# Slot tables of a two-expert routing: comparisons in 16 bit against constant tables

**Profiler page.** How to read it: one execution, slowest core, us unless ns; L and a number is a source line. 1 busy time by engine, 2 the same in 40 slices (tenths; PEclk the granted TensorE clock), 3 DMA queues, 4 the chain that set the end, 5 groups by cost and what they waited for, 6 DMA issues and landing times.

```text
span 365.5 us, 11622 instructions
## 1 busy us (share of the span) xinstructions
PE 329.2 (90%) x4083; PEld 285.0 (78%) x4086; DVE 229.4 (63%) x707; ACT 176.2 (48%) x503; POOL 163.7 (45%) x219
## 2 busy tenths in 40 slices
PE   0877899999999899989798789999999999999985
PEld 0556677878999778767575479999999999999944
DVE  4758877783113689989889568766664444444414
ACT  1536466467465664566658523333334444444401
POOL 9130674010000787612302554455558888884320
PEclk9999999999999999999969989999999999999999
DMA  7990113101660111011036299887788989981038
GB/s 224 348 321 23 39 53 108 42 2 47 194 175 29 39 38 39 9 61 60 3 117 218 72 291 387 233 270 230 241 255 272 284 262 289 299 265 40 19 87 282
DMA packets 36665, 57.25 MB, mean 157 GB/s; under 512 B 4320, under 2 KB 15904, under 8 KB 36608
## 3 DMA queue, kind: packets, MB, share of 16 engines
q1 hardware_dynamic: 31840, 46.14, 40.3%
q0 software_dynamic: 4192, 9.31, 8.1%
q10 hardware_dynamic: 576, 1.05, 0.9%
HBM read 46.59 MB, written 9.90 MB: 155 GB/s over the span
## 4 chain that ended last, share of the span: by engine, by line
PE 69%; DVE 13%; issue 5%; DMA 5%; ACT 5%; POOL 1%; SPq 1%; ACTq 0%; DVEq 0%; POOLq 0%
PE bank L1308 18%; PE bank L1290 9%; PE bank L1317 4%; PE bank L1014 4%; PE bank L1094 4%; PE bank L1080 4%; PE bank L987 3%; DVE rmax L1533 2%; PE bank L1037 2%; DMA xn<-y_rows 2%; DMA cb<-in_cb 2%; DVE shared L1537 2%; PE bank L1263 2%; PE bank L1002 2%; DVE rden L1737 1%
## 5 line engine op out<-in xcount | busy, mean ns | idle before, releaser
L1308 PE MATMUL bank<-kf,shared 128*128 128x128 f32 x624 | 77.2, 278 | 0.0
L1308 PEld LDWEIGHTS bank<-kf,shared 128*128 128x128 f32 x624 | 74.6, 195 | 0.4
L549 POOL DMA_INDIRECT y_rows<-rows,to x39 | 39.9, 1023 | 39.2 <-DVE rows L1790 35.9
L841 ACT ACTIVATE we<-bank,bcol 128x128 f32<-128x128 f32 x78 | 24.6, 363 | 55.5 <-PE bank L1308 55.5
L1782 DVE SCALAR_TENSOR_TENSOR we<-bank,bcol,we 128x128 f32<-128x128 f32 x78 | 23.7, 346 | 41.5 <-ACT we L841 41.5
L543 POOL DMA_INDIRECT rows<-xn_rows,from x39 | 38.3, 982 | 18.6 <-issue 10.1
L1290 PE MATMUL bank<-xtT,shared 128*128 128x128 f32 x312 | 41.4, 276 | 0.8 <-ACT xtT L809 0.5
L1290 PEld LDWEIGHTS bank<-xtT,shared 128*128 128x128 f32 x312 | 38.0, 192 | 1.4 <-ACT xtT L809 0.7
L1533 DVE TENSOR_REDUCE rmax<-bank 128x8 f32<-128x512 f32 (+2 forms) x48 | 30.1, 628 | 13.3 <-PE bank L987 10.4
L826 ACT ACTIVATE kexp<-bank,bcol 128x128 f32<-128x128 f32 x78 | 24.5, 363 | 28.9 <-PE bank L1290 26.9
L463 POOL TENSOR_TENSOR shared<-gkgv,cf 64x128 f32<-64x128 f32 x8 | 3.2, 401 | 77.8 <-ACT gkgv L642 77.7
(11 more groups left out here) (257 smaller groups left out, 662.5 us busy)
## 6 DMA issues: line engine op xcount, KB each, us to landing
shared<-in_w1s SPq DMA_DIRECT2D x39, 512.0 KB, 4.5
shared<-in_w1s SPq DMA_DIRECT2D x39, 256.0 KB, 4.3
we<-in_we SPq DMA_DIRECT2D x8, 514.0 KB, 3.7
xn_rows<-xn SPq DMA_DIRECT2D x8, 256.0 KB, 2.4
x<-in_x SPq DMA_DIRECT2D x4, 256.0 KB, 3.6
xs_rows<-kf POOLq DMA_DIRECT2D x4, 256.0 KB, 7.9
y_rows<-kf POOLq DMA_DIRECT2D x4, 256.0 KB, 10.5
w1s<-in_w1s SPq DMA_DIRECT2D x2, 512.0 KB, 15.3
```

Source lines behind the costliest of these rows:

```text
L549: pool.indirect_dma_start(out=y1_rows, in_=ysb[:, i % 4, :], in_offset=None, out_offset=bass.IndirectOffsetOnAxis(ap=to1[:, i:i + 1].bitca ...
L841: last = act.activation(sil2[:, (k - 1) % 2, a, :], bank[(1, 3)[(k - 1) % 2]][:, P * a:P * a + P], ACT.Silu, bias=bias(e, 4 + a))
L1308: mm = pe.matmul(bank[(1, 3)[(k - 1) % 2]][:, P * f:P * f + P], wglb[:, (k - 1) % NWB, a, P * f:P * f + P], zT2[:, (k - 1) % 2, a, :], sta ...
```

**Starting point.**

| | us |
|---|---|
| median of 3 runs (365.66 to 368.62) | 368.42 |
| profiled execution, its own time | 367.29 |
| its span | 365.5 |
| PE busy (90%) | 329.2 |
| DVE busy (63%) | 229.4 |
| ACT busy (48%) | 176.2 |
| POOL busy (45%) | 163.7 |
| matmuls of L1308, 624 of them | 77.2 |

**Reference program.**

```python
gout = x @ Wgate + bgate
topv, topi = jax.lax.top_k(gout, K)            # K = 2
topw = jax.nn.softmax(topv, axis=-1)
combine = jnp.sum(jax.nn.one_hot(topi, E) * topw[..., None], axis=-2)
...
y = jnp.einsum('bsef,efh->bseh', o, W3) + b3
return jnp.einsum('bse,bseh->bsh', combine, y)
```

**Change tried.** The one-hot tables get a new layout with the 32 columns innermost, and are made in 16 bit against tables of constants that GpSimd fills during layer 0 (`rows_of_lo`, `rows_of_hi`). `is_lo` is made by two instructions instead of 32, and TensorE waits twice instead of 32 times. The column's number plus one is now multiplied into `held` and not into `is_lo`. The sums are decoded in two steps without the reciprocal.

```diff
-        is_lo = sb("is_lo", [P, 2 * T, P], BF16)
-        held = sb("held", [P, 2 * T, 2, J1], BF16)
+        is_lo = sb("is_lo", [P, P, 2 * T], BF16)
+        held, in_column = sb("held", [P, 2, J1, 2 * T], BF16), sb("in_column", [P, J1, 2 * T], BF16)
+    b["row"] = np.broadcast_to(n + 1, (P, 2 * T))
+        slot, lo, hi = sb("slot", [P, 2, T]), sb("lo", [P, 2, T], BF16), sb("hi", [P, 2, T], BF16)
+        rows_of_lo, rows_of_hi = sb("rows_of_lo", [P, P, 2 * T], BF16), sb("rows_of_hi", [P, J1, 2 * T], BF16)
...
+                if n == FFN0_AFTER:
+                    pool.wait_ge(s_cb, 16)
+                    pool.tensor_copy(rows_of_lo[:], cbf("iota", P).unsqueeze(2).broadcast_to([P, P, 2 * T])).then_inc(s_tables, 1)
+                    pool.tensor_copy(rows_of_hi[:], cbf("iota", J1).unsqueeze(2).broadcast_to([P, J1, 2 * T])).then_inc(s_tables, 1)
...
-            act.activation(held[:, :, 1, :], held[:, :, 0, :], ACT.Copy, scale=c("part", 1)).then_inc(s_ids, 1)
+            act.activation(held[:, 1], in_column[:], ACT.Copy, scale=c("part", 1)).then_inc(s_ids, 1)
...
                 for i in range(2 * T):
-                    pe.wait_ge(s_islo, i + 1)
-                    mm = pe.matmul(inverse_bank[:, 0:2 * J1], is_lo[:, i, :], held[:, i, :, :], start=(i == 0), stop=(i == 2 * T - 1))
+                    if i % T == 0:
+                        pe.wait_ge(s_islo, i // T + 1)
+                    mm = pe.matmul(inverse_bank[:, 0:2 * J1], is_lo[:, :, i], held[:, :, :, i], start=(i == 0), stop=(i == 2 * T - 1))
                 mm.then_inc(s_inv, 1)
...
-                tt(held[:, :, 0, :], c("iota_j", width).unsqueeze(1).broadcast_to(shape), hi_n[:, 0:n].unsqueeze(2).broadcast_to(shape), ALU.is_equal)
+                dve.wait_ge(s_tables, 2)
+                tt(in_column[:], rows_of_hi[:], hi_n.unsqueeze(1).broadcast_to(shape), ALU.is_equal)
                 dve.sem_inc(s_dveset, 1)
+                own.mark(dve.tensor_tensor(held[:, 0], in_column[:], cbf("row", n).unsqueeze(1).broadcast_to(shape), ALU.mult))
...
-                for i in range(2 * T):
-                    dve.tensor_scalar(is_lo[:, i, :], cbf("iota", P), lo_n[:, i:i + 1], float(i + 1), ALU.is_equal, ALU.mult).then_inc(s_islo, 1)
+                for k in range(2):
+                    rows = slice(T * k, T * k + T)
+                    dve.tensor_tensor(is_lo[:, :, rows], rows_of_lo[:, :, rows], lo_n[:, rows].unsqueeze(1).broadcast_to([P, P, T]), ALU.is_equal).then_inc(s_islo, 1)
...
-                ts(once[:], bank[4][:, 0:J1], 1.0, ALU.max)
-                own(dve.reciprocal(share[:], once[:]))
-                stt(share[:], bank[4][:, J1:2 * J1], 1.0 / P, share[:], ALU.add, ALU.mult)
-                stt(from1[:], share[:], float(2 * T), once[:], ALU.mult, ALU.add)
+                own(dve.tensor_copy(number[:], bank[4][:, 0:J1]))
+                stt(from1[:], bank[4][:, J1:2 * J1], float(2 * T), number[:], ALU.mult, ALU.add)
                 dve.sem_inc(s_route, 1)
-                ts(rocc[:], bank[4][:, 0:J1], 1.0, ALU.is_ge)
+                stt(ra[:], bank[4][:, J1:2 * J1], float(2 * T), number[:], ALU.mult, ALU.add)
+                ts(rocc[:], number[:], 1.0, ALU.is_ge)
...
-                stt(ra[:], share[:], float(2 * T), once[:], ALU.mult, ALU.add)
```

More of the change, by code:

```diff
@@ L80 @@
 at = 0
-for name, width in (("ident", 128), ("heads", 128), ("heads_hgd", 128), ("mine", 4), ("mine_u", 2), ("gk_head", 8), ("rep8", 8), ("rep4", 4), ("rep2", 2), ("later", 64), ("head", P // 8), ("iota_e", 8), ("iota_j", J1),
+for name, width in (("ident", 128), ("heads", 128), ("heads_hgd", 128), ("mine", 4), ("mine_u", 2), ("gk_head", 8), ("rep8", 8), ("rep4", 4), ("rep2", 2), ("later", 64), ("head", P // 8), ("iota_e", 8),
                     ("trash0", J0), ("trash1", J1), ("reset", 128), ("thresholds", 16), ("thresholds_one", E), ("row_high", 1), ("row_low", T), ("part", 1)):
@@ L88 @@
 at = 0
-for name, width in (("before", 128), ("not_after", 128), ("ones", 128), ("iota", 128), ("spread", 128), ("local", 512), ("first", 512)):
+for name, width in (("before", 128), ("not_after", 128), ("ones", 128), ("iota", 128), ("spread", 128), ("local", 512), ("first", 512), ("row", 2 * T)):
     CB[name] = at
@@ L109, in constants @@
     f["iota_e"] = np.broadcast_to(np.arange(E), (P, E))
-    f["iota_j"] = np.broadcast_to(np.arange(J1), (P, J1))
     f["trash0"] = N + P * np.arange(J0)[None] + p[:, None]
@@ L211, in program @@
             sb("r_" + n, [P, T]) for n in ("m1", "m2", "id1", "id2", "esum", "gate", "keep", "w1c", "w2c", "e21", "own_pos"))
-        slot, lo, hi = sb("slot", [P, 2, T]), sb("lo", [P, 2, T]), sb("hi", [P, 2, T])
+        slot, lo, hi = sb("slot", [P, 2, T]), sb("lo", [P, 2, T], BF16), sb("hi", [P, 2, T], BF16)
+        rows_of_lo, rows_of_hi = sb("rows_of_lo", [P, P, 2 * T], BF16), sb("rows_of_hi", [P, J1, 2 * T], BF16)
         slot_i, lo_i, hi_i = sb("slot_i", [P, 2, T], I32), sb("lo_i", [P, 2, T], I32), sb("hi_i", [P, 2, T], I32)
-        is_lo = sb("is_lo", [P, 2 * T, P], BF16)
-        held = sb("held", [P, 2 * T, 2, J1], BF16)
+        is_lo = sb("is_lo", [P, P, 2 * T], BF16)
+        held, in_column = sb("held", [P, 2, J1, 2 * T], BF16), sb("in_column", [P, J1, 2 * T], BF16)
         cnt, tiles, tiles_end, base = (sb("e_" + n, [P, E]) for n in ("cnt", "tiles", "end", "base"))
@@ L220, in program @@
         te_f, te = sb("te_f", [P, 1]), sb("te", [P, 1], I32)
-        once, share = sb("once", [P, J1]), sb("share", [P, J1])
+        number = sb("number", [P, J1])
         neg_bq = sb("neg_bq", [P, 1])
@@ L338, in program @@
         s_brow, s_b3, s_bcol = sem("bias_rows_in"), sem("b3_in"), sem("bias_columns")
-        s_te = sem("tile_experts")
+        s_te, s_tables = sem("tile_experts"), sem("row_tables")
         s_yk = s_we + [s_rout1]
@@ L1453, in slot_factors @@
                 own.wait()
-                shape = [P, n, width]
+                shape = [P, width, n]
                 hi_n = hi[:].rearrange("p k t -> p (k t)")
-                tt(held[:, :, 0, :], c("iota_j", width).unsqueeze(1).broadcast_to(shape), hi_n[:, 0:n].unsqueeze(2).broadcast_to(shape), ALU.is_equal)
+                dve.wait_ge(s_tables, 2)
+                tt(in_column[:], rows_of_hi[:], hi_n.unsqueeze(1).broadcast_to(shape), ALU.is_equal)
                 dve.sem_inc(s_dveset, 1)
+                own.mark(dve.tensor_tensor(held[:, 0], in_column[:], cbf("row", n).unsqueeze(1).broadcast_to(shape), ALU.mult))
             def tokens_at_slots():
                 lo_n = lo[:].rearrange("p k t -> p (k t)")
-                for i in range(2 * T):
-                    dve.tensor_scalar(is_lo[:, i, :], cbf("iota", P), lo_n[:, i:i + 1], float(i + 1), ALU.is_equal, ALU.mult).then_inc(s_islo, 1)
+                for k in range(2):
+                    rows = slice(T * k, T * k + T)
+                    dve.tensor_tensor(is_lo[:, :, rows], rows_of_lo[:, :, rows], lo_n[:, rows].unsqueeze(1).broadcast_to([P, P, T]), ALU.is_equal).then_inc(s_islo, 1)
             def sources():
                 dve.wait_ge(s_inv, 1)
-                ts(once[:], bank[4][:, 0:J1], 1.0, ALU.max)
-                own(dve.reciprocal(share[:], once[:]))
-                stt(share[:], bank[4][:, J1:2 * J1], 1.0 / P, share[:], ALU.add, ALU.mult)
-                stt(from1[:], share[:], float(2 * T), once[:], ALU.mult, ALU.add)
+                own(dve.tensor_copy(number[:], bank[4][:, 0:J1]))
+                stt(from1[:], bank[4][:, J1:2 * J1], float(2 * T), number[:], ALU.mult, ALU.add)
                 dve.sem_inc(s_route, 1)
-                ts(rocc[:], bank[4][:, 0:J1], 1.0, ALU.is_ge)
+                stt(ra[:], bank[4][:, J1:2 * J1], float(2 * T), number[:], ALU.mult, ALU.add)
+                ts(rocc[:], number[:], 1.0, ALU.is_ge)
             def targets():
                 trash = c("trash1", J1)
-                stt(ra[:], share[:], float(2 * T), once[:], ALU.mult, ALU.add)
                 tt(rb[:], ra[:], trash, ALU.subtract)
```

**Forecast.** The prediction took the layer-1 routing's path through TensorE's matmuls and the decoding to the gather as the bound: 0.1 us from masks plus 0.6 from decoding, copies free, saves 0.7 of 368.42, giving 367.7 us, range 365.2 to 369.9.

**Outcome.** The kernel now needs 1.8% more time.

| | before | after |
|---|---|---|
| median, us | 367.17 (365.66 to 368.62, 4 runs) | 373.65 (373.50 to 373.94, 4 runs) |
| profiled execution, its own time | 367.29 | 373.5 |
| its span | 365.5 | 371.6 |
| PE busy | 329.2 | 330.9 |
| DVE busy | 229.4 | 230.0 |

The ratio is 1.0178, with a 95% interval of 1.0124 to 1.0232: the kernel became slower by 6.5 us in the medians. Busy times hardly show it, except for 5.3 us more on GpSimd. The two places where time is lost show when the same instruction is looked up in both traces and the starts are compared.

The account below looks back on a forecast made before the run.

Parts of the forecast that it names:

- The step that failed: GpSimd's two table copies in layer 0: at most some 17 us, inside 43.65 us of GpSimd idle time, costing nothing.
- The decoding: Layer-1 routing, between matmuls and first gather: the reciprocal (0.40 us) and the 0.20 us step behind it go, saving 0.6 us.
- The masks: Layer-1 routing, VectorE: two instructions of 2 to 4.5 us replace 32; matmuls hardly wait for them, so only 0.1 us saved.
- The stride: Layer-1 routing's 32 matmuls: reading at 64 bytes' stride may double their 83 ns, adding 2.7 us, to about 370.4 us.

**Why the prediction was wrong.**

**Main cause.** A saving of 0.7 us was forecast, to 367.7 us, and the kernel lost 6.5 us (373.65 against 367.17). It became slower because GpSimd's two table copies, 4.8 us without a gap at 74 us, shut VectorE out of a multiply with both inputs in SBUF: it took 5.29 us instead of 0.43. With the two copies alone added to the kernel before, the time was 371.93 us (5.0 more than 366.96 beside it); with the copies moved into a stretch where VectorE does no such work, the changed kernel took 368.75 us instead of 373.65; with the copies at their place, cut into eleven pieces that each wait for the one before, 368.65 us.

**The step that failed.** The prediction said that the copies fall into a stretch in which GpSimd stands idle for 43.65 us, and so cost nothing. The idle time was there, and the copies took 4.8 us of it, well under the estimate of at most 17 us. But idle time of an engine says only that the engine is free, not that its work leaves the others alone. The prediction asked who waits for the copies (nobody, for 120 us) and not whom they hold up while they run. The trace of before had the sign: two of the eight multiplies of this kind took 1.29 and 1.38 us instead of 0.43, each beside a GpSimd multiply of 1.03 us, and ended 0.28 us after it. The one that the copies later held was not among them: it ended at 75.17, just before the idle time began at 75.24, so the two rows side by side showed no overlap.

**How the shut-out works.** Cut into eleven pieces one right behind the other, the copies held the multiply for 6.44 us, to the end of the last piece; with a semaphore wait between the pieces, which leaves some 0.06 us between them, it got in after the first, at 1.12 us. So it is not the bytes moved, and not the length of one instruction, but that GpSimd never let go. In all these cases the multiply ended 0.28 us after the GpSimd instruction that had held it. The Trainium skill says in "SBUF — State Buffer", section "Who interferes with whom", that a VectorE instruction with two SBUF inputs contends with a GpSimd instruction that reads SBUF, and that the order of issue decides which of the two is fully blocked. This case agrees that VectorE is blocked, with 5.29 us against 0.43. The order in the trace does not tell the winner: the multiply's record starts 0.24 us before that of the first copy, behind small GpSimd multiplies, and still it waited for both copies. In the kernel before it starts at the same point among the same small multiplies and was not held, so what the copies behind them change at that point stays open. That the hold outlasts the single instruction is what the runs with pieces add. It works in both directions: in the routing a GpSimd addition took 1.24 us instead of 0.73 beside the new mask instructions of VectorE.

**What the stall cost beyond itself.** The multiply lost 4.86 us; the two traces moved 6.4 us apart by 88 us, because TensorE, short of work until 82.5 us, was granted half its clock until about 88 us. With the copies alone added, the granted clock was 1.00 from 80 to 84 us and 0.57 from 84 to 88, and the traces moved 5.4 us apart for the same stall. The part beyond the stall is read from these traces and differs between them; no run kept the stall and removed the low clock. With gaps between the pieces the clock was 1.00 there throughout.

**The decoding: right.** The forecast was 0.6 us saved by the missing reciprocal and the step behind it. From the last matmul to the first gather it became 0.80 us instead of 1.47, 0.67 saved.

**The masks: a wait that was misread.** Two instructions were forecast at 2 to 4.5 us. They took 2.44 us and were ready 1.5 us early, as said. But the forecast counted only 0.1 us for it, because it took the 32 matmuls before, 83 ns each on average, to run at their own pace. They did not: the first 21 started 37 ns apart, and the last 11 some 163 ns apart, each just after its mask. At 37 ns throughout, the 32 would have taken about 1.4 us, so 1.3 us of the 2.66 were the wait for the masks, and its end was worth that much. Two things hid it: the stride, next, and 0.51 us that the new mask instructions cost by drawing out the GpSimd addition on which the matmuls wait.

**The stride: named as the danger, and its price right by luck.** The prediction gave as the strongest way to the other side that matmuls reading at a stride of 64 bytes take twice as long, for 2.7 us. The group took 4.91 us instead of 2.66, 2.25 more, which looks like that doubling. It is a fourfold pace, 148 ns against 37, or about 3.5 us, less the 1.3 us of waiting for masks that ended. With the copies held back and the tables laid out again for reading at unit stride, the matmuls started 65 ns apart at half clock; at the stride it was 147 at half clock and 150 at full. The Trainium skill says in "SBUF — State Buffer", in a note of the section "Door 1: The DMA port swizzle (why `[64,N]` ≈ `[32,N]`)", that each access which goes on to a new line of 16 bytes pays for it; every element here is on a line of its own, and the trace agrees with 148 against 37 ns. This should have been a term of the sum.

**What remains without the copies' cost.** With the copies held back, what remains of the change is a loss of 1.8 us against the kernel before (1.005, 1.0018 to 1.0083), not the forecast gain of 0.7. The terms read from the traces give 2.25 + 0.51 - 0.67 = 2.1 us. From GpSimd's last but one addition for the keys to the first gather it was 9.72 us in the kernel before and also with the copies alone added, and 11.80 to 11.83 us in the four kernels with the new routing and the matmuls at the stride, wherever the copies stood. No run took away the stride without another cost.

So a loss of 5 us that was not seen, one of 2.25 us that was seen and thought unlikely, and one of 0.5 us that was not seen stand against a gain of 0.67 us that was sized rightly.

**What to carry to other kernels.**

Before moving work to an idle GpSimd, look at what VectorE runs in that stretch and just before it: here a multiply with both inputs in SBUF waited until GpSimd paused, it counted as busy while it waited, and the sign was an instruction several times as long as its like (5.29 us against 0.43). Put such work where VectorE reads from a bank, or leave gaps: the same copies with a semaphore wait between short pieces took 368.65 us, against 368.75 with the copies moved away. A layout that makes one engine's instruction fast should be priced at the engine that reads it: here it ended a wait of 1.3 us for the masks and made TensorE's matmuls 3.5 us slower. And before a group's mean is called its own pace, look at the starts one by one: a mean of 83 ns was 21 matmuls at 37 ns and 11 that waited.

**What the runs showed of the hardware that was not expected.**

- GpSimd instructions back to back held a VectorE instruction over all eleven of them (6.44 us), though each was short (4.49 us for eight).
- VectorE's 16-bit comparison of 2,048 elements took 1.22 us when it wrote runs of 16 neighbours and 9.55 us when it wrote with a stride of 256 bytes; ScalarE's copy of 1,248 elements with a strided output of the same kind took 5.65 us instead of 1.36.
- The small matmuls (128x128 weights, 78 columns, 16 bit) felt the clock at unit stride and not at the stride of 64 bytes: they started 37 ns apart at full clock and 65 at half with the first, 150 and 147 with the second.
